# Two blocks joined, list entries in pairs, and bulk loads cut into parts, in a six-layer decoder on one core

## The chip, the core and the metric

The kernel runs on one core of a Trainium2 chip. A core has five engines with a program each: TensorE (matmul), VectorE, ScalarE, GpSimd and SyncE (called PE, DVE, ACT, POOL and SP in the profile). They share the on-chip memory SBUF, TensorE writes to the eight banks of PSUM, and 16 DMA engines move data between SBUF and the device's memory. Engines wait for each other on semaphores that the kernel sets by hand. The metric is the device time of one execution in microseconds (us), the median of several runs; lower is better.

## The reference

`x` is 32 sequences of 64 tokens of 128 features. Six layers follow each other, each with a residual and a layer norm:

```
x = _layernorm(x + _L0_attn_ref(x, ...))          # differential self-attention, 16 half heads of 8, softmax over 64 keys
x = _layernorm(x + _L0_xattn_ref(x, ctx, ctx, ...)) # cross-attention to the context, 16 heads of 8
x = _layernorm(x + _L0_ffn_ref(x, ...))           # 8 experts of 128x128, silu, the best two weighted
x = _layernorm(x + _L1_attn_ref(x, ...))          # attention over the batch of 32 at each position, 16 heads of 64
x = _layernorm(x + _L1_xattn_ref(x, ctx, ...))    # linear layer, plus the context's mean through another
x = _layernorm(x + _L1_ffn_ref(x, ...))           # norm, 8 experts 128 -> 512 -> 128, silu, the best two weighted, residual
```

All is float32. The last layer picks two of eight experts for each of the 2048 tokens, and only those two are computed.

## The kernel before

The 2048 tokens are 16 tiles of 128 (`NT`). The program is a row of blocks; at the end of a block every engine drains and waits for all others. `in_steps(n, (lag, part), ...)` writes a software pipeline: in step i each engine's program has its parts in the order of the list, part with lag k for tile i + k. This order, and the semaphores, are all that sets the schedule.

- **First block** (L1349 to L1368, in `build`): SP loads the early pack of weights and the whole transposed input `xt_a` (1 MB). VectorE waits for both, fills `zeros` (128x1950) and cuts the experts' biases into bf16 parts.
- **`pair_attentions`**: both attention layers of `L0` as one pipeline of 32 tiles, 36 steps or so. SP runs `load_late` beside it (L1370): the tokens `res_a`, the context `ct` (1 MB), the late pack (3.5 MB), and then the fill of `sorted_dram` with zeros (8.8 MB), each as one DMA, all at once.
- **`first_experts`**: SP loads `x_w2`, the last experts' second weights, in eight DMAs.
- **`sequence_linear`**: the third attention and the linear layer, per tile. Its end is the routing of the last layer: `gate` (TensorE, L836) gives the logits of a tile, `choose` and `masks` (VectorE, L945 and L951) find the two experts, `counts` (GpSimd, L1058) adds them up, `rank` (TensorE, L842) makes a running count, `pick` (VectorE, L960) the row in the sorted buffer, and `scatter` (GpSimd, L1068) writes the tile's rows there with two indirect DMAs. Each expert has an area in `sorted_dram`. In a step, `choose` and `masks` have lag -3 and stand late in VectorE's list; `counts` has lag -3, `rank`, `pick` and `scatter` lag -4.
- **`last_experts`**: a block of its own. VectorE turns the counts into a list of 39 slots (`SLOTS`), each a tile of 128 sorted rows (`area`) and its expert (`owner`). SP then, for each slot, reads `area` from SBUF into a register (L1145), loads the rows (L1147), reads `owner` (L1152) and loads that expert's first weights, 256 KB, into a ring of four (L1153). TensorE transposes the rows (L1174), multiplies by the first weights (`hidden`, L1181) and, after silu on ScalarE, by the second (`output`, L1189), whose place it finds by reading `owner` too (L1185). GpSimd scatters the results (L1286), and at the end they are gathered, weighted, normalised and stored.

In `last_experts` SP first waits for the list (`step`, `AREA`) and for all 32 scatters (L1138, L1139), and its loop is `in_steps(SLOTS, (2, rows_in), (0, weights_in))` (L1155).

Of the kernel before, what the change touches and what calls it, by code (L numbers as in the profile page):

```python
# [22 lines left out]
NPAIR, HD, VD = 8, 8, 16  # L23

# [102 lines left out]
def pair_attentions(nc, psum, layers, logits, c, background, prepare):  # L127
# [12 lines left out]
    with ExitStack() as ctx:  # L140
# [38 lines left out]
        block.sync(background)  # L179
# [7 lines left out]
        def _(pe):  # L187
# [24 lines left out]
            def queries_keys(t):  # L212
                w = layers[layer(t)]
                till(pe, ot_ready, t - 5)
                till(pe, qk_out, t)
                if t == NT:
                    pe.wait_ge(*c["late_loaded"])
# [305 lines left out]
def first_experts(nc, banks, w, xt, x_res, logits, xpos, c, background, fold):  # L523

    with ExitStack() as ctx:
# [19 lines left out]
        block.sync(background)  # L545
# [105 lines left out]
def folded_heads(nc, ctx, banks, w):  # L651
# [42 lines left out]
    return {"tildes": tildes, "products": products, "kept": kept, "folded": folded}  # L694


def sequence_linear(nc, banks, w, xpos, ct, res, between, rows, ranked, sorted_dram, filled, c):
# [15 lines left out]
    with ExitStack() as ctx:  # L713
# [5 lines left out]
        xg, xk, ka = sb("xg", [P, 2, P]), sb("xk", [P, 2, P]), sb("ka", [P, 2, H1, P])  # L719
# [3 lines left out]
        u = sb("u", [P, 2, H1, P])  # L723
# [15 lines left out]
        ps_k, ps_g, ps_n = banks[3][:, 0:NE], banks[4][:, 0:NE], banks[5][:, 0:NE]  # L739
# [24 lines left out]
        def _(pe):  # L764
# [77 lines left out]
            def rank(t):  # L842
# [8 lines left out]
                if t == NT - 1:  # L851
# [5 lines left out]
                     (1, residual_t), (-3, tokens_t), (-4, rank), (2, forms(3)), (-3, gate), (0, project))  # L857

        @block.vector
        def _(dve):  # L860
# [75 lines left out]
            def rows_out(t):  # L936
                dve.wait_ge(root_lin_step, 2 * t + 2)
                nc.vector.tensor_scalar(rows[:, t, 1:1 + P], y_lin[:, t % 2], mv_lin[:, t % 2, 0:1], roots_lin[:, t % 2, 0:1],
                                        ALU.subtract, ALU.mult).then_inc(z_ready, 1)
# [20 lines left out]
            def pick(t):  # L960
# [7 lines left out]
            in_steps(NT, (-3, rows_out), (-1, statistics), (1, context_out), (1, softmax), (2, form_out), (-2, linear_out), (0, weighted_out),  # L968
                     (-3, last_residual), (-1, scaling), (1, residual), (1, sums), (-2, moments_lin), (-4, pick), (-3, choose), (1, probs_t), (-3, masks))

        @block.scalar
        def _(act):
# [51 lines left out]
            def normed_t(t):  # L1024
# [5 lines left out]
                     (1, exponent), (2, form_out(2)), (1, token_major), (2, form_out(3)))  # L1030

        @block.gpsimd
        def _(pool):
# [5 lines left out]
            def tables(t):  # L1039
                if t == 2:  # L1040
                    nc.gpsimd.tensor_copy(earlier[:], c["earlier"]).then_inc(tables_ready, 1)
# [26 lines left out]
            def scatter(t):  # L1068
                if t == 0:
                    pool.wait_ge(filled[0], filled[1])  # L1070
# [7 lines left out]
            in_steps(NT, (-1, keep_residual), (3, tokens), (3, tables), (1, normalise), (-3, counts), (-4, scatter))  # L1078
        return ps_n
# [396 lines left out]
```

## Time and profile before

| | |
|---|---|
| median of 3 runs | 580.84 us (577.34 to 581.31) |
| the profiled execution | 577.3 us, its span 575.5 us |
| TensorE busy | 479.5 us (83%) |
| VectorE busy | 364.0 us (63%) |
| ScalarE busy | 279.6 us (49%) |
| GpSimd busy | 215.7 us (37%) |
| DMA | 39.87 MB, mean 69 GB/s |
| mean granted TensorE clock | 0.923 of full |

Times in the rows are microseconds from the span's start. A row of the timeline has the start, the duration, the engine, the line of the kernel, the operation, what is written and read, and in brackets how long the engine was idle before it and what ended that. An engine that is busy part of the time is no bound by itself; what counts is which engine the others wait for in a stretch.

### The profile page before, as it was taken

How to read it: one execution, taken by the hardware profiler on the slowest of the kernel's cores; microseconds unless marked ns; L12 is line 12 of the kernel's file. 1: busy time of each engine (PE TensorE's matmuls, PEld its weight loads, DVE VectorE, ACT ScalarE, POOL GpSimd, SP SyncE). 2: the span in 40 equal slices, each digit the busy share in tenths (PEclk: the TensorE clock that was granted, in tenths of full speed). 3: DMA queues.
4: the chain of work that ended last, by engine and by line, in shares of the span. 5: the costliest groups of instructions: out<-in, count | busy, mean ns of one | idle time of the engine just before them, and what ended most of it. 6: DMA issues, size and time to landing. Idle time of an engine off the chain costs nothing. (4 is left out here: it accounts for less than half of the span.)

```text
span 575.5 us, 16884 instructions
## 1 busy us (share of the span) xinstructions
PE 479.5 (83%) x5722; PEld 377.7 (66%) x5722; DVE 364.0 (63%) x1122; ACT 279.6 (49%) x699; POOL 215.7 (37%) x348
## 2 busy tenths in 40 slices
PE   1988999999987999869999999999971298889900
PEld 1667787888865444457888788788751198888900
DVE  2556888878853888845577787787862333333344
ACT  1557999888864544424254453553531122222203
POOL 0324666665422122222113434344345034334323
PEclk9988999999986999959999999999995599999965
DMA  3994000000003200000000000000001266666442
GB/s 129 398 413 187 3 5 3 3 5 4 3 3 85 63 1 0 0 1 1 2 1 2 20 10 11 20 13 15 16 18 37 61 169 178 175 169 172 144 160 73
DMA packets 24798, 39.87 MB, mean 69 GB/s; under 512 B 3232, under 2 KB 16416, under 8 KB 24336
## 3 DMA queue, kind: packets, MB, share of 16 engines
q1 hardware_dynamic: 21392, 33.64, 18.4%
q0 software_dynamic: 2272, 4.67, 2.4%
q8 instruction: 48, 0.79, 0.6%
q10 hardware_dynamic: 1056, 0.52, 0.3%
q14 instruction: 30, 0.25, 0.1%
HBM read 24.12 MB, written 14.70 MB: 67 GB/s over the span
## 5 line engine op out<-in xcount | busy, mean ns | idle before, releaser
L773 PE MATMUL bank<-seq_xg,fold_form 128*128 128x128 f32 x512 | 70.2, 284 | 1.4 <-POOL seq_xg L1037 1.2
L773 PEld LDWEIGHTS bank<-seq_xg,fold_form 128*128 128x128 f32 x512 | 64.6, 199 | 6.0 <-issue 4.4
L1286 POOL DMA_INDIRECT results<-ffn_ys,ffn_target x39 | 37.3, 957 | 68.5 <-DVE ffn_ys L1256 68.2
L833 PE MATMUL bank<-fold_mix,seq_u 128*128 128x128 f32 x512 | 60.8, 277 | 0.0
L1204 ACT ACTIVATE ffn_hid<-bank 128x512 f32<-128x512 f32 x39 | 23.3, 598 | 73.9 <-PE bank L1181 73.9
L833 PEld LDWEIGHTS bank<-fold_mix,seq_u 128*128 128x128 f32 x512 | 58.4, 192 | 0.0
L1181 PE MATMUL bank<-ffn_xst,ffn_w 128*128 128x128 f32 x312 | 45.2, 290 | 11.3 <-DMA ffn_w<-in_w 10.2
L1181 PEld LDWEIGHTS bank<-ffn_xst,ffn_w 128*128 128x128 f32 x312 | 39.5, 198 | 15.6 <-DMA ffn_w<-in_w 15.4
L1248 DVE TENSOR_SCALAR ffn_xst<-bank,late 128x128 f32<-128x128 f32 x39 | 16.0, 410 | 48.3 <-PE bank L1174 48.3
L299 DVE TENSOR_REDUCE pair_top<-bank 128x16 f32<-128x1024 f32 x32 | 38.5, 1203 | 6.9 <-PE bank L195 6.9
L1189 PE MATMUL bank<-last_w,ffn_hid 128*128 x312 | 41.9, 278 | 0.1
L435 POOL TENSOR_TENSOR pair_km<-pair_qk,early 128x512 f32<-128x512 f32 x32 | 33.4, 1043 | 20.8 <-ACT pair_qk L384 20.8
L359 ACT ACTIVATE pair_probt<-bank 128x512 f32<-128x512 f32 x64 | 35.0, 595 | 12.3 <-PE bank L208 12.3
L305 DVE TENSOR_TENSOR pair_score<-bank,pair_top 128x1024 f32<-128x1024 f32 x32 | 39.2, 1224 | 1.1
L1189 PEld LDWEIGHTS bank<-last_w,ffn_hid 128*128 128x128 f32 x312 | 38.5, 194 | 0.4 <-issue 0.3
L245 PEld LDWEIGHTS bank<-pair_va,pair_probt 64*64 64x64 f32 x2048 | 33.2, 135 | 6.9 <-issue 6.9
L245 PE MATMUL bank<-pair_va,pair_probt 64*64 64x17 f32 (+1 forms) x2048 | 36.3, 205 | 0.9 <-ACT pair_probt L359 0.8
L1075 POOL DMA_INDIRECT sorted<-rows,seq_slot x32 | 31.7, 990 | 13.5 <-issue 13.5
L560 PE MATMUL bank<-late,moe_xs 128*128 128x512 f32 x64 | 36.0, 645 | 0.0
L208 PE MATMUL bank<-early,pair_prob 128*128 128x128 f32 x256 | 35.4, 283 | 0.2
L404 ACT ACTIVATE pair_prob<-pair_score 128x1024 f32<-128x1024 f32 x32 | 34.0, 1062 | 0.7 <-DVE pair_score L305 0.7
L1056 POOL TENSOR_TENSOR res_b<-seq_normed,seq_context 128x128 f32<-128x128 f32 x16 | 7.2, 453 | 67.2 <-DVE seq_normed L921 67.2
(218 smaller groups left out, 1037.7 us busy)
## 6 DMA issues: line engine op xcount, KB each, us to landing
ffn_w<-in_w SPq DMA_DIRECT2D x39, 256.0 KB, 2.8
sorted<-zeros SPq DMA_DIRECT2D x1, 8775.0 KB, 35.6
late<-in_late SPq DMA_DIRECT2D x1, 3451.5 KB, 14.0
ffn_xs<-sorted SPq DMA_DIRECT2D x39, 65.0 KB, 2.3
last_w<-in_w SPq DMA_DIRECT2D x8, 256.0 KB, 4.7
ffn_taken<-results SPq DMA_DIRECT2D x8, 256.0 KB, 4.4
xt_a<-in_xt SPq DMA_DIRECT2D x1, 1024.0 KB, 6.2
ct<-in_ct SPq DMA_DIRECT2D x1, 1024.0 KB, 8.3
```

Source lines behind the costliest of these rows:

```text
L208: last = nc.tensor.transpose(ps_t[half][:, P * j:P * j + P], prob[:, g:g + 2, :].rearrange("p g k -> p (g k)"), c["ident"])
L245: last = nc.tensor.matmul(ps_o[n][cols, g % 2, g // 2, :], probt[rows, g // 2, cols], va[n][rows, t % 2, u, g, :], start=True, stop=True)
L299: nc.vector.reduce_max(top[:].rearrange("p (r j) -> p r j", r=R), ps_s.rearrange("p r (j k) -> p r j k", k=S), axis=AX.X).then_inc(top_rea ...
L305: nc.vector.tensor_tensor(score[:].rearrange("p (r j) k -> p r j k", r=R), ps_s.rearrange("p r (j k) -> p r j k", k=S), top[:].rearrange(" ...
L359: nc.scalar.activation(probt[:, 4 * half:4 * half + 4, :], ps_t[half].rearrange("p (j q) -> p j q", j=4), ACT.Copy).then_inc((probt0_ready ...
L404: nc.scalar.activation(prob[:], score[:], ACT.Exp).then_inc(prob_ready, 1)
L560: nc.tensor.matmul(ps_e[2 * p + h][:], xs[:, p], w["expert"][:, cols], start=False, stop=True).then_inc(expert_done, 1)
L773: last = nc.tensor.matmul(ps_a[n % 2][:, P * j:P * (j + 1)], w["form"][:, 4 * n + j, :], xg[:, t % 2], start=True, stop=True)
L833: last = nc.tensor.matmul(ps_y, u[:, t % 2, h, :], w["mix"][:, h, :], start=h == 0, stop=h == H1 - 1)
L1181: last = nc.tensor.matmul(ps_h[t % 2][:, P * f:P * f + P], w1[:, t % RW, P * f:P * f + P], xst[:, t % 2], start=True, stop=True)
L1189: last = nc.tensor.matmul(ps_z[t % 2][:, 0:P], hid[:, t % 2, f, :], w["w2"][:, bass.ds(e, 1), f, :].rearrange("p e d -> p (e d)"), start=f ...
L1286: nc.gpsimd.indirect_dma_start(results, bass.IndirectOffsetOnAxis(target[:, t:t + 1], axis=0), ys[:, t % RY], None).then_inc(ys_sent[t % R ...
```

## The change

- The first block loads `xt_a` in four DMAs, each with a semaphore. SP waits for the first one alone, VectorE for the early pack alone; TensorE waits for part n when it first needs a tile of it. `zeros` is gone: GpSimd fills `rows` with zeros instead, and the fill copies from there.
- `load_late` gets `reached(t)`, a wait until the scores of tile t are done. Context and late pack go in six parts each, one pair after tiles 1 to 6; `x_w2` moves here, two DMAs per tile after tiles 7 to 10; the fill goes in nine parts after tiles 11 to 19.
- `last_experts` no longer opens a block. It returns a function for each engine, which `sequence_linear` calls at the end of that engine's program. Its ring of weights lies in `fold_wt`, its sums in `wide`, which hold `ka` and `u` before.
- `choose` and `masks` get lag -4 and stand second and third in VectorE's list, `counts` gets lag -4 and stands first in GpSimd's.
- VectorE packs `area` and `owner` of a slot into one integer (`place`) and two slots into one (`places`). SP and TensorE read one list entry per two slots and unpack it with register arithmetic. SP issues the first four weight loads before it waits for the scatters, and the waits for list entries change from `AREA` and `OWNER` to `PLACES`.

```diff
-                sp.dma_start(xt_a[:], a["xt"]).then_inc(loaded, 16)
-                sp.wait_ge(loaded, 32)
+                for n in range(NT // XT_TILES):
+                    part = slice(XT_TILES * P * n, XT_TILES * P * (n + 1))
+                    sp.dma_start(xt_a[:, part], a["xt"][:, part]).then_inc(xt_loaded[n], 16)
+                sp.wait_ge(loaded, 16)
+                sp.wait_ge(xt_loaded[0], 16)
...
-                nc.vector.memset(zeros[:], 0.0).then_inc(zeroed, 1)
...
+            @block.gpsimd
+            def _(pool):
+                nc.gpsimd.memset(rows[:], 0.0).then_inc(zeroed, 1)
...
-        block.sync(background)
+        block.sync(lambda sp: background(sp, lambda t: sp.wait_ge(scores_done, t + 1)))
...
-            sp.dma_start(ct[:], a["ct"]).then_inc(loaded_late, 16)
-            sp.dma_start(packed["late"][:], a["late"]).then_inc(loaded_late, 16)
+            for n in range(LATE_PARTS):
+                reached(1 + n)
+                for tile, src in ((ct, a["ct"]), (packed["late"], a["late"])):
+                    columns = src.shape[1]
+                    part = slice(columns * n // LATE_PARTS, columns * (n + 1) // LATE_PARTS)
+                    sp.dma_start(tile[:, part], src[:, part]).then_inc(loaded_late, 16)
...
+            for e in range(NE):
+                reached(1 + LATE_PARTS + e // 2)
+                sp.dma_start(x_w2[:, e], a["w2"][e].rearrange("(f p) d -> p f d", p=P)).then_inc(prepared, 16)
             sp.wait_ge(zeroed, 1)
+            for n in range(ZERO_PARTS):
+                reached(5 + LATE_PARTS + n)
...
-            in_steps(NT, (-1, keep_residual), (3, tokens), (3, tables), (1, normalise), (-3, counts), (-4, scatter))
+            in_steps(NT, (-4, counts), (-1, keep_residual), (3, tokens), (3, tables), (1, normalise), (-4, scatter))
+            last["gpsimd"](pool)
...
+        def unpacked(engine, t):
+
+            if t == SLOTS - 1:
+                both = engine.value_load(place[0:1, t:t + 1], min_val=0, max_val=NE * SORTED_TILES - 1)
+                return [(both % NE, both // NE)]
+            both = engine.value_load(places[0:1, t // 2:t // 2 + 1], min_val=0, max_val=2 ** ONE * NE * SORTED_TILES - 1)
+            first, second = both % 2 ** ONE, both // 2 ** ONE
+            return [(first % NE, first // NE), (second % NE, second // NE)]
...
-            sp.wait_ge(step, AREA)
-            sp.wait_ge(c["scattered"], 16 * 2 * NT)
+            sp.wait_ge(step, PLACES)
...
-            in_steps(SLOTS, (2, rows_in), (0, weights_in))
+            for t in range(0, RW, 2):
+                for n, (e, at) in enumerate(unpacked(nc.sync, t)):
+                    weights_in(t + n, e)
+            sp.wait_ge(c["scattered"], 16 * 2 * NT)
+            for t in range(0, SLOTS, 2):
+                for n, (e, at) in enumerate(unpacked(nc.sync, t)):
+                    rows_in(t + n, at)
+                    if t >= RW:
+                        weights_in(t + n, e)
```

What SP does in the slot loop, two slots of the steady part, before (`TENSOR_LOAD` reads a list entry into a register, `ISA` is register arithmetic or a range check, `ffn_w` the ring of weights):

```order
L1145 TENSOR_LOAD ffn_area
L1145 ISA x2
L1147 ISA
L1147 DMA ffn_xs<-sorted 128x130
L1152 TENSOR_LOAD ffn_owner
L1152 ISA x2
L1153 ISA
L1153 DMA ffn_w<-in_w 128x512
```

These eight rows are one slot, and two slots are twice that. Now two slots are (the ring of weights is `fold_wt`):

```order
L1154 TENSOR_LOAD ffn_places
L1154 ISA x2
L1166 ISA
L1166 DMA ffn_xs<-sorted 128x130
L1171 ISA
L1171 DMA fold_wt<-in_w 128x512
L1166 ISA
L1166 DMA ffn_xs<-sorted 128x130
L1171 ISA
L1171 DMA fold_wt<-in_w 128x512
```

Four list loads with their checks became one; the four DMAs and their address arithmetic stand as before.

GpSimd's program in a step of the routing, before (`seq_chosen` and `seq_before` are `counts`, `sorted` is `scatter`, `seq_xg` and `seq_probn` belong to later tiles):

```order
L1056 TENSOR_TENSOR res_b<-seq_normed,seq_context 128x128
L1037 TENSOR_SCALAR seq_xg<-xt_b,late 128x128
L1049 TENSOR_TENSOR seq_probn<-seq_prob,seq_rsum 128x512
L1063 TENSOR_TENSOR seq_chosen<-seq_mask 128x8
L1066 TENSOR_TENSOR seq_before<-seq_before,seq_chosen 128x8
L1075 DMA sorted<-rows,seq_slot 2246400x1 x2
```

and now:

```order
L1076 TENSOR_TENSOR seq_chosen<-seq_mask 128x8
L1079 TENSOR_TENSOR seq_before<-seq_before,seq_chosen 128x8
L1069 TENSOR_TENSOR res_b<-seq_normed,seq_context 128x128
L1049 TENSOR_SCALAR seq_xg<-xt_b,late 128x128
L1062 TENSOR_TENSOR seq_probn<-seq_prob,seq_rsum 128x512
L1086 DMA sorted<-rows,seq_slot 4259840x1 x2
```

Before, the counts were those of the tile after the one that is scattered behind them; now they are of the same tile, so they stand behind the scatters of the tile before.

SP's program beside the attention pipeline, before:

```order
L1372 DMA res_a<-in_x 128x16x128
L1373 DMA ct<-in_ct 128x2048
L1374 DMA late<-in_late 128x6903
L1377 DMA eb<-eb_short 1x128x8 x3
L1379 DMA sorted<-zeros 1152x1x1950
```

and now, with four more pairs of `ct` and `late` in the place of the dots:

```order
L1413 DMA res_a<-in_x 128x16x128
L1419 DMA ct<-in_ct 128x341
L1419 DMA late<-in_late 128x1150
...
L1419 DMA ct<-in_ct 128x342
L1419 DMA late<-in_late 128x1151
L1422 DMA eb<-eb_short 1x128x8 x3
L1425 DMA last_w<-in_w 128x4x128 x8
L1429 DMA sorted<-rows 128x1950 x9
```

Three large DMAs became 21, each group behind a wait for a tile's scores, and eight came in from the next block.

## Rows read from the trace of the kernel before

**Rows 1.** Timeline, start: start us, us, engine, line, operation, [idle before]

```profile
0.72 0.41 SPq L1352 DMA_DIRECT2D early<-in_early  x1
...
7.45 0.17 DVE L1360 MEMSET ones<- 3x128 bf16 x1 [7.45 <-DMA xt_a<-in_xt]
7.97 1.68 DVE L1361 MEMSET zeros<- 128x1950 f32 x1 [0.36 <-issue]
...
11.01 0.77 PE L220 MATMUL bank<-xt_a,early 128*128 128x128 f32 x2 [11.01 <-PEq L1349]
```

**Rows 2.** The page's DMA issues: count, KB each, us to landing

```profile
early<-in_early SPq DMA_DIRECT2D x1, 415.0 KB, 3.1
```

**Rows 3.** Groups of GpSimd by shape: count | busy us, mean ns | idle before

```profile
L458 POOL TENSOR_SCALAR res_a<-pair_y,pair_moments,pair_roots 128x128 f32<-128x128 f32 x16 | 12.7, 794 | 34.3 <-ACT pair_roots L374 34.3
...
L643 POOL COPY moe_xs<-xt_a 128x128 f32 x10 | 2.9, 291 | 0.0
```

**Rows 4.** Windows: PE, PEld, DVE, ACT, POOL busy (count), PEclk, DMA share, GB/s

```profile
20.00:40.00 20.00, 17.18 (x339) 13.51 (x341) 11.28 (x16) 12.68 (x30) 6.07 (x9) 0.91 1.00 410
...
500.00:520.00 20.00, 17.62 (x146) 16.48 (x145) 7.13 (x27) 5.11 (x9) 8.49 (x9) 1.00 0.66 176
```

**Rows 5.** Timeline of TensorE, score matmuls of the attention pipeline

```profile
23.96 0.69 PE L195 MATMUL bank<-pair_km,pair_qk 32*64 32x256 f32 x16
...
35.50 0.68 PE L195 MATMUL bank<-pair_km,pair_qk 32*64 32x256 f32 x11 [2.54 <-issue]
...
53.30 0.69 PE L195 MATMUL bank<-pair_km,pair_qk 32*64 32x256 f32 x16
...
57.75 0.69 PE L195 MATMUL bank<-pair_km,pair_qk 32*64 32x256 f32 x16
```

**Rows 6.** Timeline, from the last tiles' routing to the first rows of a slot

```profile
437.80 0.21 POOL L1063 TENSOR_TENSOR seq_chosen<-seq_mask 128x8 bf16<-128x8 f32 x1
...
438.73 0.16 DVE L966 SCALAR_TENSOR_TENSOR seq_slot<-seq_slotf,late 128x2 uint32<-128x2 f32 x1
...
442.63 0.96 POOL L1075 DMA_INDIRECT sorted<-rows,seq_slot  x1 [0.30 <-issue]
446.70 0.29 DVE L1215 TENSOR_TENSOR ffn_ex<-ranked 128x128 f32<-128x128 f32 x1 [7.81 <-PEq L713]
...
449.99 0.20 DVE L1236 TENSOR_TENSOR ffn_area<-ffn_overf,late 128x39 int32<-128x39 f32 x1
...
451.23 2.59 SPq L1147 DMA_DIRECT2D ffn_xs<-sorted  x3
...
453.18 0.45 PE L1174 MATMUL bank<-early,ffn_xs 128*128 128x128 f32 x1 [14.65 <-DMA ffn_xs<-sorted]
```

**Rows 7.** Line L713, the block's end: ns min/median/max, first and last start us

```profile
L713 POOLq DRAIN  x1: 6294/6294/6294, 440.1 to 440.1; - x1
```

**Rows 8.** Chain that ended last, in order of time: start us, us, what

```profile
457.34 2.07 PE bank L1181 x8
...
465.70 0.89 PE bank L1181 x8
...
546.19 1.17 PE bank L1189 x8
```

**Rows 9.** Line L1152, SP's read of `owner`: ns min/median/max, start us

```profile
L1152 SPq TENSOR_LOAD <-ffn_owner x39: 263/268/319, 453.9 to 539.0; - x39
L1152 SPq FUSED_REGOPS  x39: 152/152/159, 454.2 to 539.3; - x39
```

**Rows 10.** Tile `ffn_w`: its loads (ns, first and last start), and their landing

```profile
L1153 SPq DMA_DIRECT2D ffn_w<-in_w x39: 332/333/347, 454.6 to 539.7; - x39
...
DMA to landing us min/median/max: 2.6/2.8/3.9
```

**Rows 11.** Timeline of TensorE in the slot loop, two transposes, nothing waited for

```profile
518.67 0.27 PE L1174 MATMUL bank<-early,ffn_xs 128*128 128x128 f32 x1
...
520.56 0.27 PE L1174 MATMUL bank<-early,ffn_xs 128*128 128x128 f32 x1
```

More of the change, by code:

```diff
@@ L23 @@
 NPAIR, HD, VD = 8, 8, 16
+XT_TILES = 4
 H1, D1 = 16, 64
@@ L215, in queries_keys @@
                 till(pe, qk_out, t)
+                if 0 < t < NT and t % XT_TILES == 0:
+                    pe.wait_ge(c["xt_loaded"][t // XT_TILES], 16)
                 if t == NT:
@@ L692, in kept, with sequence_linear @@
                                  scale=1.0 if half < 2 else float(D1 ** -0.5)).then_inc(folded, 1)
-    return {"tildes": tildes, "products": products, "kept": kept, "folded": folded}
-def sequence_linear(nc, banks, w, xpos, ct, res, between, rows, ranked, sorted_dram, filled, c):
+    return {"wt": wt, "tildes": tildes, "products": products, "kept": kept, "folded": folded}
+def sequence_linear(nc, banks, w, xpos, ct, res, between, rows, ranked, sorted_dram, wide, c, last):
     with ExitStack() as ctx:
@@ L857, in _ @@
                      (1, residual_t), (-3, tokens_t), (-4, rank), (2, forms(3)), (-3, gate), (0, project))
+            pe.wait_ge(picked_ready, NT)
+            last["tensor"](pe)
         @block.vector
@@ L1030, in _ @@
                      (1, exponent), (2, form_out(2)), (1, token_major), (2, form_out(3)))
+            last["scalar"](act)
+        block.sync(last["sync"])
         @block.gpsimd
@@ L1164, in _, with tensor @@
             sp.wait_ge(out_sent, 16 * NT)
-        @block.tensor
-        def _(pe):
+        def tensor(pe):
             pe.wait_ge(prepared[0], prepared[1])
-            pe.wait_ge(step, OWNER)
+            pe.wait_ge(step, PLACES)
             def tokens_t(t):
@@ L1332, in build @@
         ZERO_PARTS = 9
-        zeros = sb("zeros", [P, SORTED_TILES // ZERO_PARTS * (P + 2)])
-        sorted_dram = nc.dram_tensor("sorted", (SORTED_TILES * P, P + 2), F32, kind="Internal").ap()
+        LATE_PARTS = 6
+        rows, x_w2 = sb("rows", [P, NT, P + 2]), sb("last_w2", [P, NE, NF, P])
+        prepared = ctx.enter_context(nc.semaphore("prepared"))
+        xt_loaded = [ctx.enter_context(nc.semaphore(f"xt_loaded{n}")) for n in range(NT // XT_TILES)]
+        sorted_dram = nc.dram_tensor("sorted", (2 ** SORTED_TILES.bit_length() * P, P + 2), F32, kind="Internal").ap()
         results = nc.dram_tensor("results", (SLOTS_SPARE * P + 2 * B * S, E), F32, kind="Internal").ap()
```

100 lines of the change are left out of this document (52 added, 48 removed).

## Prediction, made before the changed kernel had run

> **What bounds the kernel now.** The profiled run took 577.3 us with a span of 575.5; the median shown is 580.84, so this execution is the fastest of the three, and the sum below is made against 577.3. I read the windows first, for stages, then the timeline of the places that the change touches, then the chain of waits, then the tiles of the last loop.
>
> Five stretches matter. (1) The start: SP issues the first load at 0.72, VectorE wakes at 7.45 when the whole input has landed, spends 1.68 on zeros, and the block's end lets TensorE begin at 11.01 [rows 1]. (2) The attention pipeline up to 52 us runs beside saturated DMA: from 20 to 40 us the share is 1.00 at 410 GB/s [rows 4]. There the score matmuls of one step start at 23.96 and those of the fifth step after it at 53.30, where the next is at 57.75, a step of 4.45 [rows 5]. Five such steps are 22.25, the trace has 29.34: 7.1 us are lost. The largest piece is at 35.50, in the middle of a group of 16 score matmuls, where TensorE had sat idle 2.54 us waiting for nothing that the profile shows [rows 5]. No data can be missing in the middle of that group, so I read it as TensorE's instructions arriving late on the same DMA engines. (3) The middle, to about 427 us, is TensorE without gaps; nothing of the change lies on its path. (4) The joint: GpSimd's last scatter is issued at 442.63 [rows 6], its drain at the block's end lasts from 440.1 for 6.29 us [rows 7], VectorE begins the slot lists at 446.70, and SP's first row load goes at 451.23 [rows 6]; the first expert matmul waits for its weights until 457.34 [rows 8]. (5) The slot loop, 457.34 to 547.36 (its last output matmuls at 546.19 for 1.17), 90.0 us for 39 slots [rows 8]. SP issues 39 weight loads between 454.6 and 539.7, one per 2.24 us, each landing 2.6 to 3.9 us later [rows 10], while TensorE, where nothing holds it, does a slot in 1.89 (518.67 to 520.56) [rows 11]. So SP bounds this loop. Behind it lie 29.9 us of combining and storing that stay as they are.
>
> **Start.** The early pack lands 3.1 us after its issue [rows 2], at 3.8. The input's megabyte then took until 7.45, 3.6 us, so a quarter of it is there at about 4.7. VectorE's remaining work from 3.8: its pieces after the zeros, 9.65 to 11.01, are 1.4 with the block's end, and the first memset 0.4. TensorE starts at 5.6: **5.4 saved**. Zeroing goes to GpSimd, 2080 columns from about 0.4 us. No such memset of GpSimd is in the trace. Below, VectorE's 1.68 for 1950 columns gives 1.8; above, GpSimd's slowest wide row, 794 ns for 128 columns, 6.2 ns each, gives 12.9 [rows 1, 3]. A copy takes 291 ns for 128, 2.3 ns each, so 4.7 [rows 3]; a memset reads nothing, so I take at most that: done by 5.1, hidden behind the 5.6.
>
> **Bulk loads in parts.** Context and late pack (4.5 MB) go in six pairs of pieces, the last experts' weights (2 MB) in four pairs, the fill (8.8 MB) in nine, one piece or pair per step of 4.45. At 410 GB/s a fill part of 0.975 MB lasts 2.4 us, so the queue empties in each step. The late pack is needed 13 steps in and is complete by the seventh; the fill is needed beyond 300 us. What was lost is bounded by 0 and 7.1; a late instruction page now meets a backlog of at most 2.4 us where before it met tens, and waits about half the time. I take **6.0 saved**. The input parts 2 to 4 are awaited by TensorE one step ahead and landed by 8 us: nothing.
>
> The Trainium skill (DMA: Bandwidth & Descriptors, Queues, rings and completion order) says that a DMA engine alternates between its queues packet by packet. By that, a page of instructions would never wait for a backlog, only share the engine, and the same bytes in parts would delay it as much as before; the sum would lack this term. The row at 35.50 shows a wait that is many data packets long, so I go by the row and keep the rule as a rival.
>
> **Order of the slot work.** VectorE does top-8 and masks one step later but early in the step; GpSimd counts ahead of its scatters. In the full steps TensorE has no idle time and VectorE's work is the same: nothing. In the last steps it costs: the counts of a tile now stand behind the two scatters of the tile before. From chosen (437.80) to the finished slot (438.73 plus 0.16) are 1.1 us [rows 6], and a pair of scatters lasts 2.8 with its gap, so a step becomes 4.3 instead of 3.3 for tiles 13 to 15. Part is won back, since scatters 11 and 12 go about 1.6 earlier. I walk it through: the last scatter is issued near 443.6 instead of 442.63, and the counts are ready near 441.5 instead of 438.5.
>
> **The joint.** Without a block's end VectorE starts the lists at 442.1. The arithmetic took 446.70 to 449.99 plus 0.2 [rows 6], two packing operations add 0.4: ready at 445.9. SP then issues four weight loads: one issue with its register work costs 0.57, a load of a list entry with unpacking 0.57 (see below), so 2 x 0.57 + 4 x 0.57 = 3.4, to 449.3; the scatters have landed by then (443.6 + 2.4). One more entry, the first row load at 450.2, landing 1.95 later as at 451.23 to 453.18 [rows 6], then 1.1 for transpose and copy at the slow clock. First expert matmul: 453.3 instead of 457.34, **4.0 saved**. Bounds: 2 (scatter tail 2 longer) to 6 (tail unchanged).
>
> **The slot loop.** SP's 2.24 per slot are two list loads and two issues. A list load is TENSOR_LOAD 0.27, register work 0.15 [rows 9] and gaps, about 0.57 of the 1.13 that one load with its issue takes (2.24 to 2.26 for two), the issue the other 0.56. A pair of slots now needs 0.57 + 4 x 0.57, and about 0.1 for the longer unpacking: 2.95, 1.5 per slot, below TensorE's 1.89. The ring is four slots deep: a weight load goes when slot t-4's matmuls end and is needed three slots and one output later, 6.7 us, against a landing of at most 3.9 plus 0.6. So TensorE sets the pace. TensorE's own loads were hidden behind matmuls before. The first three slots keep their slow start, 457.34 to 465.70, 8.4 us [rows 8]; then 35 slots x 1.89 = 66.3 and the last three groups 3.0: 77.7 instead of 90.0, **12.3 saved**. Traffic rises from 176 GB/s at a share of 0.66 [rows 4] by 2.24 / 1.89 to about 208 and 0.78. GpSimd's scatters (0.96) and ScalarE (0.6) stay below the pace. If cover is gone, slots run at up to 2.24.
>
> **Sum.** 5.4 + 6.0 + 4.0 + 12.3 = 27.7; 577.3 - 27.7 = 549.6, about **550 us**.
>
> **Rivals.**
> (a) Splitting changes nothing in the instruction waits: the bytes are the same and the busy time of the queues too, only spread over 19 steps. For it: half the steps are still busy when a page comes. Against: the stalls stood only where the backlog was tens of us. 577.3 - 21.7 = 555.6. It is what the Trainium skill's rule on alternating queues, named above, would make of the change.
> (b) SP or the weights stay the bound in the loop: waits in program order hold row loads behind weight loads, or landings grow with the share of 0.78. For it: SP has only 0.4 us of room per slot. Against: 2 us of slack per load. With nothing gained, 561.9; halfway, 555.7.
> (c) The GpSimd memset takes its upper price: it ends at 13.3, TensorE starts at 13.6, 2.6 later instead of 5.4 earlier: 557.6.
> (d) Slower than before: each of the 19 bursts stops TensorE, since one page of instructions is used about once per step. At 2.54 us each that is 48 in place of 7.1: 577.3 - 21.7 + 41.2 = 596.8. It decides from 28.8 / 19 = 1.5 us per burst. Against: under a queue that never emptied, 7.1 us were lost in five steps, 1.4 per step, and here it empties in each.
> (e) The change does not do what it says: the row loads still wait for the lists, so the joint gives nothing: 553.6. It lies within the forecast's range.
>
> **Numbers.** Forecast with its own range 545 to 554: 0.70, with (e) in it. (a) 0.12, (b) 0.08, (c) 0.04, (d) 0.03, something else 0.03. The range 543 to 559 takes in (a) and half of (b), and the case that all terms reach their upper ends (5.6 + 7.1 + 6 + 12.5 = 31.2, so 546, and some room below for clock regained). About 1% is what a measurement of this kernel tells from no change. All cases but (d) and a few mishaps are faster by over 1%: faster 0.95, same 0.02, slower 0.03.
>
> **What would show it.** Right: first matmul at about 5.6; score matmuls at even 4.4 us from 20 to 100 us with no idle over 1 us; lists ready near 446 and first expert matmul near 453; weight loads 1.9 us apart, with SP waiting for TensorE; no idle of TensorE on the weights. Wrong: a first matmul after 13 (c); idle gaps of no shown cause in steps 2 to 20 (a, d); weight loads 2.1 us apart or more (b); last scatter later than 445. The sum is also wrong if TensorE's clock falls in the denser loop, where it was granted 1.00 [rows 4].

## The result, and the profile after it

The changed kernel takes 553.22 us (median of 4 runs, 551.12 to 555.06), the kernel before 580.57 beside it: a ratio of 0.954, 95% interval 0.949 to 0.959. The forecast was 550.0, range 543 to 559. The profiled execution took 553.6 with a span of 551.7, against 575.5 before: 23.8 us less, where the sum had 27.7. By the medians it is 27.4 less.

**The start.** Timeline of the changed kernel, which answers to [rows 1]:

```profile
0.72 1.83 POOL L1409 MEMSET rows<- 128x2080 f32 x1 [0.29 <-POOLq L1515]
1.20 1.84 SPq L1390 DMA_DIRECT2D xt_a<-in_xt  x4
4.21 0.17 DVE L1398 MEMSET ones<- 3x128 bf16 x1 [4.21 <-DMA early<-in_early]
...
6.38 0.76 PE L223 MATMUL bank<-xt_a,early 128*128 128x128 f32 x2 [6.38 <-PEq L1384]
```

GpSimd's zeros take 1.83 us for 2080 columns, so they cost nothing. VectorE wakes at 4.21 and TensorE begins at 6.38, 4.6 earlier than at 11.01.

**The attention pipeline.** Score matmuls of the changed kernel, the first and the eighth group, which answer to [rows 5]:

```profile
9.32 1.16 PE L196 MATMUL bank<-pair_km,pair_qk 32*64 32x256 f32 x16
...
38.82 0.69 PE L196 MATMUL bank<-pair_km,pair_qk 32*64 32x256 f32 x16
```

The same two groups stood at 13.95 and 53.30 before: 39.35 us then, 29.50 now. Of these 9.9 us, 2.0 lie in the step from the second group to the third, 6.1 us before (17.85 to 23.96) and 4.1 now (13.21 to 17.32). In that step eight matmuls took, before,

```profile
19.11 1.97 PE L208 MATMUL bank<-early,pair_prob 128*128 128x128 f32 x8
```

and the same eight in the changed kernel

```profile
14.21 1.09 PE L209 MATMUL bank<-early,pair_prob 128*128 128x128 f32 x8 [0.30 <-ACT pair_prob L407]
```

Before, they took nearly twice as long, like eight matmuls of this size in the slot loop at half and at full clock (2.04 and 1.06 us), though the profile's column of the granted clock has 1.00 here in both kernels. The step does not follow the bulk loads: it takes 4.1 us in the changed kernel, in old_order and in all_at_once, where the whole backlog is back, 4.4 in rows_first, and 5.3 to 6.1 in the ten other profiles; the eight matmuls take 1.09 us in the first four and 1.97 in the ten. So 2.0 of the 9.9 are not the parts' doing. I call it the early step below.

Windows (columns as in [rows 4]) show TensorE nearly always busy, at a DMA share of 0.64 instead of 1.00, and, in the slot loop, at 20.00 of 20:

```profile
20.00:40.00 20.00, 19.78 (x502) 15.39 (x499) 16.33 (x34) 18.11 (x47) 10.49 (x17) 1.00 0.64 188
...
480.00:500.00 20.00, 20.00 (x178) 19.75 (x177) 8.59 (x33) 6.23 (x11) 10.24 (x11) 1.00 0.74 206
```

**The end of the routing.** The last score matmuls of the sequence part, before:

```profile
410.46 1.06 PE L789 MATMUL bank<-seq_ka,seq_xg 128*32 128x512 f32 x8
```

and in the changed kernel, with the last long group of TensorE behind them:

```profile
398.20 1.06 PE L791 MATMUL bank<-wide,seq_xg 128*32 128x512 f32 x8
...
410.94 5.43 PE L835 MATMUL bank<-fold_mix,wide 128*128 128x128 f32 x32
```

At 398.20 the changed kernel is 12.3 us ahead. At its last scatter, 434.15 instead of 442.63, it is only 8.5 ahead. Such a group of 32 took 3.81 us at full clock one step earlier (402.76) and takes 5.43 here: the granted clock was 0.69 from 409 to 414 us.

**The joint.** Timeline of the changed kernel, which answers to [rows 6]:

```profile
434.15 0.96 POOL L1086 DMA_INDIRECT sorted<-rows,seq_slot  x1 [0.30 <-issue]
```
```profile
435.80 0.18 DVE L1267 SCALAR_TENSOR_TENSOR ffn_places<-ffn_place 128x19 int32<-128x19 int32 x1
```
```profile
437.12 2.79 SPq L1171 DMA_DIRECT2D fold_wt<-in_w  x4
440.80 4.32 SPq L1166 DMA_DIRECT2D ffn_xs<-sorted  x5
```
```profile
443.69 0.45 PE L1199 MATMUL bank<-early,ffn_xs 128*128 128x128 f32 x1 [11.96 <-DMA ffn_xs<-sorted]
444.73 2.04 PE L1206 MATMUL bank<-ffn_xst,fold_wt 128*128 128x128 f32 x8 [0.60 <-DVE ffn_xst L1279]
```

From the last scatter's issue to the first expert matmul 10.6 us pass, 14.7 before. The lists no longer wait for GpSimd's drain and begin at 432.01, 2.1 us ahead of the last scatter; the first row load does wait for four weight issues.

**The slot loop.** It lasts from 444.73 to 524.06, 79.3 instead of 90.0. What SP waits for (us in total, times, longest), and two transposes 32 slots apart, which answer to [rows 10, 11]:

```profile
SPq L1171 <- PE bank L1206: 16.9, 32, 1.7
```
```profile
456.42 0.27 PE L1199 MATMUL bank<-early,ffn_xs 128*128 128x128 f32 x1
...
518.05 0.27 PE L1199 MATMUL bank<-early,ffn_xs 128*128 128x128 f32 x1
```

SP now waits for TensorE, and a slot takes 61.63 / 32 = 1.926 us.

The ledger of the two profiles, in us saved:

| stretch | before | after | saved |
|---|---|---|---|
| to the first matmul | 11.01 | 6.38 | 4.6 |
| to the first score group | 2.94 | 2.94 | 0.0 |
| first score group to the last experts' products (L682, L684) | 166.5 | 156.7 | 9.9 |
| to the sequence part's last score matmuls | 230.0 | 232.2 | -2.2 |
| to the last scatter | 32.2 | 36.0 | -3.8 |
| to the first expert matmul | 14.7 | 10.6 | 4.1 |
| slot loop | 90.0 | 79.3 | 10.7 |
| combining and storing | 28.1 | 27.6 | 0.5 |

### The profile page after: what moved, and what is told of

Same layout as the page of the kernel before. It is cut to its first block, busy times and chain, and to the rows that moved or that the text cites. A ratio compares the mean times of both kernels' runs of the same rounds, so it can differ in the third digit from the quotient of the medians.

```text
span 551.7 us, 16674 instructions
## 1 busy us (share of the span) xinstructions
PE 472.7 (86%) x5722; PEld 375.9 (68%) x5722; DVE 365.4 (66%) x1123; ACT 279.1 (51%) x699; POOL 217.1 (39%) x349
## 4 chain that ended last, share of the span: by engine, by line
PE 45%; DVE 4%; issue 2%; DMA 1%; POOL 1%; SPq 1%; ACT 0%; POOLq 0%; ACTq 0%; DVEq 0%
PE bank L775 11%; PE bank L835 11%; PE bank L1206 7%; PE bank L1218 7%; PE bank L803 3%; PE bank L791 3%; PE bank L823 1%; PE bank L1199 1%; DVE wide L1298 1%; DVE wide L1302 1%; PE bank L819 1%; POOL sorted L1086 1%; DVE ffn_stats L1306 1%; DMA wide<-results 1%; DMA ffn_xs<-sorted 0%
## 5 line engine op out<-in xcount | busy, mean ns | idle before, releaser
L835 PE MATMUL bank<-fold_mix,wide 128*128 128x128 f32 x512 | 62.4, 281 | 0.0
L835 PEld LDWEIGHTS bank<-fold_mix,wide 128*128 128x128 f32 x512 | 60.1, 196 | 0.0
L1206 PE MATMUL bank<-ffn_xst,fold_wt 128*128 128x128 f32 x312 | 43.5, 284 | 1.2 <-DVE ffn_xst L1279 1.2
L1218 PE MATMUL bank<-last_w,ffn_hid 128*128 x312 | 43.1, 282 | 0.0
L1206 PEld LDWEIGHTS bank<-ffn_xst,fold_wt 128*128 128x128 f32 x312 | 40.0, 201 | 1.8 <-issue 1.8
L209 PE MATMUL bank<-early,pair_prob 128*128 128x128 f32 x256 | 33.6, 273 | 0.6 <-ACT pair_prob L407 0.3
## 6 DMA issues: line engine op xcount, KB each, us to landing
late<-in_late SPq DMA_DIRECT2D x3, 575.5 KB, 5.4
```

Of the source, the lines that this page charges most:

```text
L835: last = nc.tensor.matmul(ps_y, u[:, t % 2, h, :], w["mix"][:, h, :], start=h == 0, stop=h == H1 - 1)
L1206: last = nc.tensor.matmul(ps_h[t % 2][:, P * f:P * f + P], w1[:, t % RW, P * f:P * f + P], xst[:, t % 2], start=True, stop=True)
L1218: last = nc.tensor.matmul(ps_z[t % 2][:, 0:P], hid[:, t % 2, f, :], w["w2"][:, bass.ds(e, 1), f, :].rearrange("p e d -> p (e d)"), start=f ...
```

## The experiments

All are edits of the changed kernel, except where it says so. Times are medians; the kernel before took 578.4 to 579.5 beside them.

### The bulk loads

**The part alone, in the kernel before.** The context and late pack in six pairs, the fill in nine parts:

```diff
+            for n in range(6):
+                reached(1 + n)
+                for tile, src in ((ct, a["ct"]), (packed["late"], a["late"])):
...
+            for n in range(ZERO_PARTS):
+                reached(11 + n)
```

> The kernel before with one part of the change alone: context and late pack in six pairs after tiles 1 to 6, the fill in nine parts after tiles 11 to 19 (the last experts' weights stay in the next block). Nothing else differs. Theory: the score groups that took 39.35 us from the first to the ninth (13.95 to 53.30) take the 29.5 of the changed kernel (9.32 to 38.82), so this part alone gives 9.8 us: 580.6 - 9.8 = 570.8, and up to 4 more or less by where the granted clock falls after 170 us. Rival: what I forecast for it, 6.0: 574.6. Of the granted clock: if it is the shift of the work in time that costs the changed kernel 2 us between 155 and 260 us and 1.9 near 411, this kernel, shifted by as much in its first half, shows a different loss there than the kernel before does.

569.19 us, ratio 0.982 (0.977 to 0.987): 10.3 less. The same two score groups:

```profile
13.18 1.16 PE L195 MATMUL bank<-pair_km,pair_qk 32*64 32x256 f32 x16
...
43.70 0.69 PE L195 MATMUL bank<-pair_km,pair_qk 32*64 32x256 f32 x16
```

30.5 us for them, against 39.35. This part alone gives 8.8 us from the first score group to the products (157.7 instead of 166.5), 0.8 of it in the early step, and 10.3 by the medians (7 to 14 by their interval). Without the early step that is 8, where 6.0 were forecast. From the products to the last score matmuls it took 230.1, like before, where the changed kernel took 232.2.

**Parts without waits.**

```diff
-        block.sync(lambda sp: background(sp, lambda t: sp.wait_ge(scores_done, t + 1)))
+        block.sync(lambda sp: background(sp, lambda t: None))
```

> The changed kernel with SP's waits for tiles taken out: context and late pack, the last experts' weights and the fill stay in their 12, 8 and 9 parts, but all are begun in one go after the input. Theory (an instruction page waits behind whatever backlog stands ahead of it, so the backlog's length counts, not the size of a DMA): the stalls of before come back, TensorE is idle with no shown cause in the middle of groups between 20 and 60 us, and of the 9.9 us that the attention pipeline gained from its first to its ninth score group all or most is lost: about 562. Rival 1 (the size of one DMA counts, a page slips in between two DMAs): score groups stay 4.45 apart, 553. Rival 2 (only the total of bytes counts): no change either, 553; the next run tells these two apart.

565.64 us, 0.977 (0.972 to 0.983) of before. The idle stretches are back, one of them in the middle of a score group again (12 matmuls left of 16):

```profile
28.74 0.93 PE L196 MATMUL bank<-pair_km,pair_qk 32*64 32x256 f32 x12 [1.17 <-issue]
38.86 0.49 PE L223 MATMUL bank<-xt_a,early 128*128 128x128 f32 x2 [2.58 <-issue]
```

From the first score group to the products it took 168.9 us, against 156.7: all of the 9.9 lost and 2 more, though the early step is as short as in the changed kernel. Cutting DMAs up does nothing while they all stand in the queue.

**Waits without parts.** One DMA each for context, late pack and fill, begun after tiles 1 and 11 (and the last experts' weights all after tile 7):

```diff
-        LATE_PARTS = 6
+        LATE_PARTS = 1
...
-            for n in range(ZERO_PARTS):
-                reached(5 + LATE_PARTS + n)
+            reached(11)
```

> The changed kernel with its parts undone and its beginnings kept: context and late pack as one DMA each after tile 1 (4.5 MB, 11 us at 410 GB/s), the last experts' weights all after tile 7, the fill as one DMA after tile 11 (8.8 MB, 21 us at that rate). Theory (backlog): stalls without a shown cause in the steps of these two bursts, 1 to 3 us each, in all 2 to 6 us slower, 555 to 559. Rival (bytes or the first 20 us alone matter): score groups stay even, 553.

563.20 us, 0.970 (0.965 to 0.976). One long idle stretch in each of the two bursts:

```profile
24.09 0.52 PE L248 MATMUL bank<-pair_va,pair_probt 64*64 64x17 f32 x19 [2.02 <-issue]
...
74.47 1.68 PE L248 MATMUL bank<-pair_va,pair_probt 64*64 64x17 f32 x53 [2.07 <-issue]
```

The mechanism held, the price was 10 us where my upper end was 6: the stretch to the products took 167.4 us, 10.7 more, of which 1.3 lie in the early step; these two rows show 4.1 idle. In the window from 70 to 80 us the clock was 0.72 and ScalarE and VectorE were at 5.2 and 5.8 of 10 (9.4 and 8.5 in the changed kernel), so a stall seems to cost more than its own idle row.

**Parts of three times the size.**

```diff
-            for n in range(ZERO_PARTS):
+            for n in range(0, ZERO_PARTS, 3):
```

> The changed kernel with the fill in three parts of 2.9 MB (7.1 us each at 410 GB/s, after tiles 11, 14 and 17) instead of nine of 1 MB in nine steps. Theory (an instruction page waits for the backlog ahead of it): each burst can hold a page for up to 7 us, of which TensorE's instructions in hand cover some; the burst of 4.5 MB cost one idle stretch of 2.0 us and that of 8.8 MB one of 2.1 and a fallen clock, so 0 to 2 us per burst here, 555. Rival (a page waits only where the DMA queues are busy for far longer than 7 us): score groups stay 4.45 apart, 553.

557.27 us, 0.962 (0.960 to 0.965), 4 more than with nine parts:

```profile
82.17 0.42 PE L248 MATMUL bank<-pair_va,pair_probt 64*64 64x17 f32 x16 [1.71 <-issue]
83.05 0.99 PE L196 MATMUL bank<-pair_km,pair_qk 32*64 32x256 f32 x16
89.03 0.69 PE L196 MATMUL bank<-pair_km,pair_qk 32*64 32x256 f32 x16
```

One of three bursts held TensorE up. With parts of about 1 MB it is rare, not gone: in ten profiles with them one such stretch over 1 us stands, in the last kernel below (1.35 us at 45.01).

### The start

```diff
-                for n in range(NT // XT_TILES):
-                    part = slice(XT_TILES * P * n, XT_TILES * P * (n + 1))
-                    sp.dma_start(xt_a[:, part], a["xt"][:, part]).then_inc(xt_loaded[n], 16)
+                sp.dma_start(xt_a[:], a["xt"]).then_inc(xt_loaded[0], 16)
```

> The changed kernel with the input in one DMA, awaited whole by SP; VectorE still waits for the early pack alone, and GpSimd still does the zeros. Theory: the input lands near 7.4 as before, the block ends at once, TensorE begins near 8.1 instead of 6.38: 1.8 us slower, 555.0, and 2.9 of the start's 4.6 us come from VectorE's work having moved from behind the landing. Rival: the landing of the early pack and VectorE's splits set the start anyway: 6.4 and no change, 553.2.

553.71 us, 0.958 (0.952 to 0.964), no difference that these runs resolve.

```profile
7.02 0.77 PE L221 MATMUL bank<-xt_a,early 128*128 128x128 f32 x2 [7.02 <-PEq L1382]
```

The first matmul is 0.64 later than in the changed kernel, whose first block eleven of the profiles have, with the first matmul at 6.13 to 6.65. The whole input lands 5.3 us after its issue; in the changed kernel the parts land 4.7 to 5.2 after theirs. All four are in flight together, so the first quarter is hardly ahead of the whole. My theory of 1.8 us was wrong; of the start's 4.6 us, about 4.0 came from VectorE's work no longer standing behind the input and its zeros. The 4.6 itself is uncertain: before_bulk_in_steps has the first block of the kernel before, and its first matmul is at 10.25, not 11.01.

### The slot loop

**Two reads per slot.** SP reads `area` and `owner` of each slot again:

```diff
+            def one(tensor, t, most):
+                return sp.value_load(tensor[0:1, t:t + 1], min_val=0, max_val=most)
...
-            for t in range(0, SLOTS, 2):
-                for n, (e, at) in enumerate(unpacked(nc.sync, t)):
-                    rows_in(t + n, at)
-                    if t >= RW:
-                        weights_in(t + n, e)
+            for t in range(SLOTS):
+                rows_in(t, one(area, t, SORTED_TILES - 1))
+                if t >= RW:
+                    weights_in(t, one(owner, t, NE - 1))
```

> The changed kernel with SP reading area and owner of each slot by themselves, as before; TensorE keeps the packed entries, and the first four weight loads still go first. Theory (SP was the bound): weight loads 2.24 us apart instead of 1.92, TensorE waits for its weights or rows, the loop from first to last expert matmul takes 79.3 + 35 x 0.32 = 90: 564.3. Rival (the loop is TensorE's, and its longer time before came from the order of SP's waits): 553.

563.64 us, 0.971 (0.966 to 0.976). A slot takes 2.25 us (18 transposes from 471.14 to 509.45), the loop 88.2, and TensorE waits for weights:

```profile
493.45 0.71 PE L1207 MATMUL bank<-ffn_xst,fold_wt 128*128 128x128 f32 x4 [1.80 <-DMA fold_wt<-in_w]
```

So SP's reads were the bound.

**One entry per slot.**

```diff
-            both = engine.value_load(places[0:1, t // 2:t // 2 + 1], min_val=0, max_val=2 ** ONE * NE * SORTED_TILES - 1)
-            first, second = both % 2 ** ONE, both // 2 ** ONE
-            return [(first % NE, first // NE), (second % NE, second // NE)]
+            both = engine.value_load(place[0:1, t:t + 1], min_val=0, max_val=NE * SORTED_TILES - 1)
+            return [(both % NE, both // NE)]
```

> The changed kernel with one list entry per slot (area and owner in one integer), not per two slots, on SP and TensorE. Theory: SP needs 0.57 for the entry and 2 x 0.57 for the issues, 1.7 us per slot, still below TensorE's 1.92, so nothing is lost: 553.2, within 0.5 us; packing two slots into one entry was worth nothing. Rival (SP is close enough to the bound that its waits add to its own time): weight loads 2.0 us apart or more, 556 or later.

552.16 us, 0.953 (0.949 to 0.957). TensorE's transposes, 20 slots apart:

```profile
470.47 0.27 PE L1195 MATMUL bank<-early,ffn_xs 128*128 128x128 f32 x1
...
508.38 0.27 PE L1195 MATMUL bank<-early,ffn_xs 128*128 128x128 f32 x1
```

1.896 us per slot against 1.926: packing area and owner into one integer gives all of the gain, packing two slots on top gives nothing and costs TensorE about 0.06 us in every second slot. That unpacking on its queue is the reason is argued, from the changed kernel's transposes, which stand by turns 1.90 and about 1.95 apart.

### The tail and the joint

**Old order.** Top-8, masks and counts at lag -3 and late in the lists, as before:

```diff
-            in_steps(NT, (-3, rows_out), (-4, choose), (-4, masks), (-1, statistics), (1, context_out), (1, softmax), (2, form_out),
+            in_steps(NT, (-3, rows_out), (-1, statistics), (1, context_out), (1, softmax), (2, form_out), (-2, linear_out), (0, weighted_out),
...
-                     (-4, pick), (1, probs_t))
+                     (-3, last_residual), (-1, scaling), (1, residual), (1, sums), (-2, moments_lin), (-4, pick), (-3, choose), (1, probs_t), (-3, masks))
...
-            in_steps(NT, (-4, counts), (-1, keep_residual), (3, tokens), (3, tables), (1, normalise), (-4, scatter))
+            in_steps(NT, (-1, keep_residual), (3, tokens), (3, tables), (1, normalise), (-3, counts), (-4, scatter))
```

> The changed kernel with top-8, masks and counts back where they stood (lag -3, late in VectorE's and GpSimd's lists). Theory: the step of tiles 13 to 15 falls from 4.13 to about 3.3 us, as before, the last scatter goes 1.5 to 2 us earlier, and so does all behind it: 551.5. Rival 1: the counts were ahead for a reason, since the slot lists need them: they were ready 4.2 us ahead of the last scatter's issue before, so no. Rival 2: the first row load is held by the four weight issues behind the lists and not by the scatters, so an earlier scatter brings only what it brings the lists: counts ready earlier as well (the same 1.5 to 2).

548.69 us, 0.948 (0.945 to 0.951): 4.5 less than the changed kernel, where I had expected 1.5 to 2. GpSimd between two tiles' scatters, old order:

```profile
421.31 0.98 POOL L1085 DMA_INDIRECT sorted<-rows,seq_slot  x1 [0.54 <-issue]
422.61 0.96 POOL L1085 DMA_INDIRECT sorted<-rows,seq_slot  x1 [0.30 <-issue]
423.58 0.22 POOL L1075 TENSOR_TENSOR seq_chosen<-seq_mask 128x8 bf16<-128x8 f32 x1
423.88 0.20 POOL L1078 TENSOR_TENSOR seq_before<-seq_before,seq_chosen 128x8 bf16<-128x8 bf16 x1
424.62 0.99 POOL L1085 DMA_INDIRECT sorted<-rows,seq_slot  x1 [0.54 <-issue]
```

**Counts first, VectorE as before.** This splits the gain by engine:

```diff
+                     (-3, last_residual), (-1, scaling), (1, residual), (1, sums), (-2, moments_lin), (-4, pick), (-3, choose), (1, probs_t), (-3, masks))
...
             in_steps(NT, (-4, counts), (-1, keep_residual), (3, tokens), (3, tables), (1, normalise), (-4, scatter))
```

> The changed kernel with top-8 and masks of VectorE back where they stood (lag -3, late in the list), while GpSimd's counts stay first with lag -4. It splits the gain of old_order (548.7 against 553.2) by engine. Theory (the counts stand behind the scatters of the tile before, on GpSimd): the step of tiles 13 to 15 stays at 4.1 us, the last scatter stays 34.3 to 37.2 us behind the last score matmuls of the sequence part, where old_order has 32.3: 552 to 553. Rival (VectorE's lag is what costs): the step falls to 2.9 to 3.3 us and the time to about 549.

552.44 us, 0.954 (0.952 to 0.956). GpSimd there:

```profile
427.40 0.98 POOL L1085 DMA_INDIRECT sorted<-rows,seq_slot  x1 [1.38 <-issue]
428.69 0.96 POOL L1085 DMA_INDIRECT sorted<-rows,seq_slot  x1 [0.30 <-issue]
429.68 0.21 POOL L1075 TENSOR_TENSOR seq_chosen<-seq_mask 128x8 bf16<-128x8 f32 x1
429.96 0.20 POOL L1078 TENSOR_TENSOR seq_before<-seq_before,seq_chosen 128x8 bf16<-128x8 bf16 x1
431.53 0.98 POOL L1085 DMA_INDIRECT sorted<-rows,seq_slot  x1 [1.37 <-issue]
```

A tile takes 4.13 us instead of 3.31. The idle time ahead of a scatter is 1.38 instead of 0.54, because the counts just done are those of the same tile: they must pass TensorE's `rank` and VectorE's `pick` before GpSimd can scatter. So the order on GpSimd costs it. From the last score matmuls to the last scatter it is 34.1 us here, 32.2 to 32.3 in the four profiles with the old order.

The order costs the joint too. In old_order the lists begin 3.9 us ahead of the last scatter, in the changed kernel 2.1, and from that scatter to the first expert matmul 9.2 us pass instead of 10.6 (10.4 in counts_first).

The rest is the clock. Nine profiles have top-8, masks and counts all moved: three take 34.3, one 36.0 and five 37.2. In all fourteen the granted clock falls to half about 22 us behind the last score matmuls and stays there to the last scatter. In the last six of the nine, and in no other, it falls once before, 11 to 13 us behind them, and comes back: for 3 to 4 us in the changed kernel, which takes 36.0, and for 6 to 7 us in the five that take 37.2. That the moved VectorE work brings this first fall on is suggested by six of nine against none of five, and not shown. The mean granted clocks of the single executions, 0.916 to 0.925 in the changed kernel's four and 0.927 or 0.928 in old_order's six, suggest that it comes in some executions of a kernel and not in others.

**Rows first.**

```diff
-            for t in range(0, RW, 2):
-                for n, (e, at) in enumerate(unpacked(nc.sync, t)):
-                    weights_in(t + n, e)
```

> The changed kernel without its four early weight loads: SP waits for the scatters first, then loads row tile and weights of each slot in turn. In the changed kernel the last scatter is issued at 434.15 and SP's first row load goes only at 440.80, behind four weight issues (437.12 to 439.9); TensorE then waits for those rows until 443.69. Theory: the scatters have landed by about 437.2, the first row load goes then, the first expert matmul at about 441 to 441.5 instead of 444.73, 3 us faster: 550.0. Rival 1 (the scatters land late, or the weights, issued 0.6 later than the rows, now arrive last): half of it or nothing, 551.5 to 553. Rival 2: what is won at the first slot is lost in the next ones, since SP then issues a pair per 1.5 us while the ring is empty: 552.

549.99 us, 0.950 (0.946 to 0.953), as expected:

```profile
438.06 0.36 SPq L1166 DMA_DIRECT2D ffn_xs<-sorted  x1
438.66 0.34 SPq L1171 DMA_DIRECT2D fold_wt<-in_w  x1
```
```profile
440.08 0.45 PE L1195 MATMUL bank<-early,ffn_xs 128*128 128x128 f32 x1 [7.91 <-DMA ffn_xs<-sorted]
441.45 2.08 PE L1202 MATMUL bank<-ffn_xst,fold_wt 128*128 128x128 f32 x8 [0.93 <-DMA fold_wt<-in_w]
```

The first transpose follows the first row load's issue by 2.0 us instead of 2.9, and the first expert matmul follows the last scatter by 6.9 us instead of 10.6. Four early weight loads cost more than they brought.

**Lists after the scatters.**

```diff
             dve.wait_ge(z_ready, 2 * NT)
+            dve.wait_ge(scattered, 16 * 2 * NT)
             last["vector"](dve)
```

> The changed kernel with one wait more: VectorE begins the slot lists only when all 32 scatters have landed, which is what GpSimd's drain at the block's end did before. Theory: the lists begin 3.3 us behind the issue of the last scatter (as SP's first row load did where rows went first: 434.58 to 438.06), so near 437.4 instead of 432.0, and since SP's four weight issues and the first row load are queued behind the lists, the first expert matmul moves by all of it: 5.4 us slower, 558.6. Rival: the weights' and rows' landing hides part of it: 556.

559.58 us, 0.965 (0.963 to 0.968), 6.4 more:

```profile
435.45 0.96 POOL L1087 DMA_INDIRECT sorted<-rows,seq_slot  x1 [0.30 <-issue]
437.83 0.29 DVE L1243 TENSOR_TENSOR ffn_ex<-ranked 128x128 f32<-128x128 f32 x1 [4.44 <-DMA sorted<-rows,seq_slot]
```

The last scatter has landed 2.4 us after its issue, not 3.3 as expected, and all of the wait goes through to the first expert matmul, 15.2 us behind that scatter instead of 10.6. Its profile also has the fallen clock (37.2 us to the last scatter, 1.2 more than in the changed kernel's). Before, the lists began 4.1 us behind the last scatter's issue [rows 6, 7], 1.7 later than the landing alone would have let them.

**Put together.** The old order, and two early weight loads instead of four:

```diff
-            for t in range(0, RW, 2):
-                for n, (e, at) in enumerate(unpacked(nc.sync, t)):
-                    weights_in(t + n, e)
+            for n, (e, at) in enumerate(unpacked(nc.sync, 0)):
+                weights_in(n, e)
...
-                    if t >= RW:
+                    if t >= 2:
```

> A version put together from what the runs showed: the changed kernel with top-8, masks and counts in their old places, and with two early weight loads instead of four, so that SP comes to its wait for the scatters just when they have landed. In old_order the first row load goes 4.9 us behind the last scatter's issue, behind four weight issues; where rows went first it went 3.5 us behind. Theory: first row load 3.5 behind the last scatter instead of 4.9, rows and weights of the first slot there together, first expert matmul 1.5 to 2.5 us earlier than in old_order: 546.7. Rival (the first slots then lack weights, since SP needs 1.5 us per slot and TensorE 2.9 at the low clock, so no): nothing lost; or the row's landing of 2.75 us instead of 2.0 beside two weight loads in flight takes 0.7 of it back: 547.4.

546.64 us, 0.944 (0.941 to 0.946).

```profile
437.20 2.13 SPq L1165 DMA_DIRECT2D ffn_xs<-sorted  x3
```
```profile
439.60 0.45 PE L1197 MATMUL bank<-early,ffn_xs 128*128 128x128 f32 x1 [10.00 <-DMA ffn_xs<-sorted]
```

The first expert matmul is at 440.64, 6.8 us behind the last scatter (433.81), against 9.2 in old_order. It is 6.6 us faster than the changed kernel and the fastest that ran. Its gain of 2.0 over old_order is what was expected, but the two intervals touch.

## Why the prediction came out as it did

**Direction and range held, the nearness is partly luck.** Faster, by the start, the bulk loads and the slot loop; the joint, the fourth mechanism named, gave 0.3 in all. Between the two profiles start, middle, joint and slot loop gave 8.3 us less than forecast, the stage of the bulk loads and the end 4.4 more. And the sum was taken from 577.3, the fastest execution of the kernel before, whose median is 580.57: by the medians 27.4 us were saved, close to the 27.7 though none of its terms came out as forecast.

**Start, 5.4 forecast, 4.6 measured.** Wrong was "a quarter of it is there at about 4.7": the four parts are in flight together, and none has landed before 5.9 (4.7 us after the first issue). The memset guess was right in kind (1.83, near the lower bound), so rival (c) is out.

**Bulk loads, 6.0 forecast, 9.9 measured in their stage, 7.8 of it theirs.** The mechanism held, the size did not. "What was lost is bounded by 0 and 7.1" was mis-sized because the five steps behind 23.96 need 21.5 us (17.32 to 38.82), not the 22.25 of five later ones (0.75); and I left a residue of 1.1 where in most profiles nothing remained. The step ahead of them gave the other 2.0, and that is no backlog but, by its longer matmuls, most likely TensorE's clock at the start, a term that my sum lacked. Rival (a) is out: the same bytes in the same parts cost 12 us more when begun at once. The Trainium skill (DMA: Bandwidth & Descriptors, Queues, rings and completion order) lets a DMA engine alternate between queues packet by packet; by that rule alone all_at_once, whole_at_steps and the changed kernel would be alike, and they are not. The measurement decides for the backlog. That the late thing is instructions is read from idle rows in the middle of groups; no row shows a page landing. Rival (d), a stall per burst, is out at 1 MB, and at 2.9 MB one of three bursts did stall.

**The middle, 0 forecast, -2.2 measured.** "TensorE without gaps; nothing of the change lies on its path" missed the gaps and the clock. At the pipeline's end before, from 165 to 180 us, TensorE was busy for 9.5 of 15 us. In the changed kernel it was busy for 10.4 us from 155 to 170, at a granted clock of 0.50, and the clock was at 0.80 on average from 170 to 175; the second group of 32 products took 3.15 us instead of 1.96. The profiles of the thirteen other kernels, the one before among them, have 230.0 to 231.2 for this stretch, so most of the 2.2 belongs to this one profile.

**Order of the slot work, -1.0 forecast, -3.8 measured.** The tile was sized rightly (4.3 forecast, 4.13). The step "part is won back, since scatters 11 and 12 go about 1.6 earlier" failed: about 2 were lost in every profile with this order, and the clock's first fall took 1.7 more here.

**The rest of the joint.** From the last scatter to the first expert matmul I had 9.7, it took 10.6: the first transpose came 2.9 us behind the row load's issue, beside four weight loads, not 1.95. So the result came near rival (e), which had the joint give nothing, by another way: the lists did go ahead of the scatters, and the gain was spent in the tail. The joint as a whole, forecast at 4.0, gave 0.3. Had the lists waited for the scatters, as in lists_after_scatters, it would have lost 4.6 more. I took the four weight issues ahead of the first row load as given, and did not price the other order, which was worth 3.

**Slot loop, 12.3 forecast, 10.7 measured.** SP's cost was right: TensorE sets the pace, weights are never waited for, rival (b) is out. The pace was not the 1.89 of [rows 11] but 1.926, which is 1.3 of the missing 1.6, from the unpacking that I had costed on SP and not on TensorE. The clock did not fall in the denser loop.

## What to carry to other kernels

Bulk transfers beside a busy engine want their total in flight kept small: start each part of about 1 MB only when the last is through, since here neither small DMAs nor late starts helped alone. When a block's end is removed, look at what is then queued ahead of the transfer that all wait for, and put that transfer first. In a software pipeline's last steps, the same operations in another order sit on the path, so price them there and not in the full steps.

## What the runs showed that I had not expected

- An instruction stall costs more than its idle row: two rows of 2.0 and 2.1 us went with 9.4 us of lost time in whole_at_steps (without the early step), and 1.71 us in fill_in_three with steps of 6.3 and 6.0 instead of 4.7 and 4.4.
- With the block's end the lists began 4.1 us behind the last scatter's issue, with a wait for its landing 2.4.
- GpSimd's memset of 128x2080 took 1.83 us, about as fast per column as VectorE's 1.68 for 1950.
- The same part of the program (products to the last score matmuls) varied from 230.0 to 232.2 us between profiles, the longest in the one whose second group of products took 3.15 us, where the others have 1.96 to 2.37.
- The early step of the attention pipeline (second to third score group) took 4.1 to 6.1 us, whatever was loaded beside it.
